# A two-layer vision tower: the embedding of the next slot in four pieces, and a first slot in three parts

### Which function is being tuned?

```python
h = _L0_tok_ref(x, W, b)                        # patches @ W + b, 768 -> 256
h = h + _L0_attn_ref(_layernorm(h), ...)        # top-25 keys by a router, softmax
h = h + _L0_ffn_ref(_layernorm(h), ...)         # 8 experts of a gate, and a shared SwiGLU
h = h + _L1_attn_ref(_layernorm(h), ...)        # scores x: x > 0: x*x + 1; -100 <= x <= 0: 1 - 0.01 x; else 0
h = h + _L1_ffn_ref(_layernorm(h), ...)         # rms norm, ternary up, gelu, rms norm, ternary down
```

### What was edited?

The first slot's patches and embedding weights are loaded, split and multiplied in three parts. In every later slot the four tiles of the next slot's embedding stand at four places of TensorE's stream instead of two, tile 0 at the end of the slot before; their statistics are taken in pairs; the split of the patches moves on ScalarE and VectorE; the transposed attention weights of tiles 2 and 3 go to four other banks; ScalarE writes all keys and the high half of the shared part. In the second half the Gram products for the rms are cut into 32-column blocks, half of them made among the up products, which have three banks in place of four; VectorE squares tiles 0 and 1 of the polynomial; the routed sums swap their operands. The core of the diff:

```diff
-        racc = sb("racc", [64, HID]); gm = sb("gm", [64, HID]); gT = sb("gT", [P, 64])
-        UP_BANKS = (4, 6, 7, 5)
-        GRAM_LAG = NF
+        racc = sb("racc", [P, 64]); gT = sb("gT", [P, 64])
+        UP_BANKS = (4, 7, 5)
+        GRAM_LAG = 4
+        TURN_BANKS = ((4, 5), (4, 5), (0, 1), (2, 3))
...
+        splits = [splits[n] for n in (0, 1, 5, 6, 2, 3, 4, 7)]
+        PARTS = 3
+        part_k = [slice(p * KP // PARTS, (p + 1) * KP // PARTS) for p in range(PARTS)]
...
-            load_patches(0)
+            for p in range(PARTS):
+                for dst, src in (raw[0], (patch, x[0, :, :, :])):
+                    sp.dma_start(dst[:, part_k[p], :], src[:, part_k[p], :]).then_inc(part_in[p], 16)
...
-            sp.wait_ge(low_w, 1)
+            sp.wait_ge(p_lo_ok, PARTS)
+            load_patches(1)
+            sp.wait_ge(low_w, PARTS)
             for dst, src in loads_wat:
...
-                    pe.wait_ge(p_hi_ok, 2 * g + 2)
-                    pe.wait_ge(p_lo_ok, 2 * g + 2)
+                    pe.wait_ge(p_hi_ok, PARTS + 2 * g)
+                    pe.wait_ge(p_lo_ok, PARTS + 2 * g)
                 for t in tiles:
-                    rows_product(PS[:, 4 + t // 2, (t % 2) * E:(t % 2 + 1) * E], (p_hi, p_lo),
+                    rows_product(PS[:, (7, 4)[t // 2], (t % 2) * E:(t % 2 + 1) * E], (p_hi, p_lo),
                                  slice(t * P, (t + 1) * P), tokW_h, slice(0, E), KP).then_inc(embed_mm, 1)
...
+                for p in range(PARTS):
+                    pe.wait_ge(high_w, p + 1)
+                    pe.wait_ge(p_hi_ok, p + 1)
+                    for t in range(TILES):
+                        part(p, t, PASSES[0:1])
+                    pe.wait_ge(low_w, p + 1)
+                    pe.wait_ge(p_lo_ok, p + 1)
+                    for t in range(TILES):
+                        m = part(p, t, PASSES[1:])
+                        if p == PARTS - 1:
+                            m.then_inc(embed_mm, 1)
...
-                if not first(g):
-                    pe.wait_ge(p_sub, TILES * g)
                 for c in range(C):
                     proj_T(c, wqkv_h, E + c * P, (x1_hi, x1_lo), k_mm)
...
 
                 if half == 0:
                     pe.wait_ge(p_exp, TILES * g + t + 1)
-                if t % 2:
-                    pe.wait_ge(pt_out, 2 * (TILES * g + t) + half - 1)
+                    if t == 2:
+                        pe.wait_ge(p_sub, TILES * g + TILES)
+                if t == 1:
+                    pe.wait_ge(pt_out, 2 * TILES * g + half + 1)
                 for hp in range(4):
                     at = (4 * half + hp) * P
-                    m = pe.transpose(PS[:, 4 + half, hp * P:(hp + 1) * P], Pm[:, t % 2, at:at + P], ident_s[:, :])
+                    m = pe.transpose(PS[:, TURN_BANKS[t][half], hp * P:(hp + 1) * P], Pm[:, t % 2, at:at + P],
+                                     ident_s[:, :])
                 m.then_inc(pt_mm, 1)
...
                 weights_T(g, 1, 1)
                 if nxt:
+                    embed(g + 1, (1,))
                     pe.wait_ge(pt_out, 2 * (TILES * g + 1) + 1)
-                    embed(g + 1, (0,))
+                    embed(g + 1, (2,))
+                    pe.wait_ge(embed_out, 2 * g + 3)
                 values(g, 1, 0)
                 values(g, 1, 1)
                 if nxt:
-                    embed(g + 1, (1, 2, 3))
-                    pe.wait_ge(embed_out, 2 * g + 3)
+                    embed(g + 1, (3,))
...
                 weights_T(g, 2, 0)
-                if not isinstance(g, int):
-                    pe.wait_ge(embed_out, 2 * g + 4)
                 weights_T(g, 2, 1)
                 values(g, 2, 0)
                 weights_T(g, 3, 0)
                 values(g, 2, 1)
                 weights_T(g, 3, 1)
-                pe.wait_ge(pt_out, 2 * (TILES * g + 3) + 1)
                 turn(0)
...
-                pe.wait_ge(hs_split, 4 * g + 4)
+                pe.wait_ge(hs_split, 2 * g + 2)
...
             A2(0)
+            pe.wait_ge(q_out, 2)
+            embed(1, (0,))
             scores(0, 0)
-            with pe.Fori(0, LAST) as i:
+            pe.wait_ge(low_w, PARTS + 6)
+            def slot_A(i, more):
                 scores(i, 1)
                 pe.wait_ge(h3_ok, 2 * i + 1)
                 attend_first(i, True)
-                attend_second(i, lambda c: transpose_chunk(i + 1, c, xn1, 4 + c, xn1_ok, xT1_mm))
+                attend_second(i, lambda c: transpose_chunk(i + 1, c, xn1, 5 - c, xn1_ok, xT1_mm))
                 A2(i + 1, lambda: turn2(i, False))
                 A4(i, False)
+                if more:
+                    embed(i + 2, (0,))
+            with pe.Fori(0, LAST - 1) as i:
+                slot_A(i, True)
+            slot_A(LAST - 1, False)
...
-                    m = pe.matmul(PS[0:64, 2, 0:HID], one_hot_w[:, k, :], wz_k[:, k, :],
+                    m = pe.matmul(PS[:, 2, 0:64], wz_k[:, k, :], one_hot_w[:, k, :],
                                   start=(k == 0), stop=(k == RB - 1))
                 m.then_inc(acc_mm, 1)
...
-                    if f == 3 and nxt:
+                    if f == 2 and nxt:
                         pe.wait_ge(Bv_out, 4 * g + 8)
-                    if f >= 4:
-                        pe.wait_ge(g_ok, NF * g + f - 3)
+                    if f >= 3:
+                        pe.wait_ge(g_ok, NF * g + f - 2)
                     for k, (part, c) in enumerate((part, c) for part in (x4_hi, x4_lo) for c in range(C)):
-                        m = pe.matmul(PS[:, UP_BANKS[f % 4], :], wup_h[:, c, f * P:(f + 1) * P], part[:, c, :],
+                        m = pe.matmul(PS[:, UP_BANKS[f % 3], :], wup_h[:, c, f * P:(f + 1) * P], part[:, c, :],
                                       start=(k == 0), stop=(k == 2 * C - 1))
                     m.then_inc(up_mm, 1)
                     if f >= GRAM_LAG:
@@ -680,19 +715,21 @@
 
                 pe.wait_ge(gl_out, NF * g + f + 1)
                 for t in range(TILES):
-                    m = pe.matmul(PS[:, 6 + t // 2, (t % 2) * E:(t % 2 + 1) * E], G_hi[:, f, t * P:(t + 1) * P],
-                                  G_both[:, f, :, t * P:(t + 1) * P], start=(f == 0 and t % 2 == 0),
-                                  stop=(f == NF - 1), skip_group_check=True)
-                    if f == NF - 1 and t % 2:
-                        m.then_inc(ss_mm, 1)
+                    for i in range(4):
+                        at = t * P + 32 * i
+                        m = pe.matmul(PS[32 * i:32 * i + 32, 6, t * 64:(t + 1) * 64], G_hi[:, f, at:at + 32],
+                                      G_both[:, f, :, at:at + 32], start=(f == 0 and t == 0), stop=(f == NF - 1),
+                                      tile_position=(0, 32 * i), skip_group_check=True)
+                if f == NF - 1:
+                    m.then_inc(ss_mm, 1)
...
             def B3_down(g, tiles):
 
                 for t in tiles:
-                    if t % 2 == 0:
-                        pe.wait_ge(msq_ok, TILES * g + t + 2)
+                    if t == 2:
+                        pe.wait_ge(msq_ok, TILES * g + TILES)
                     for k, (part, f) in enumerate((part, f) for part in (G_hi, G_lo) for f in range(NF)):
-                        m = pe.matmul(PS[:, 6 + t // 2, (t % 2) * E:(t % 2 + 1) * E],
+                        m = pe.matmul(PS[:, 7 - t // 2, (t % 2) * E:(t % 2 + 1) * E],
                                       part[:, f, t * P:(t + 1) * P], wdn_h[:, f, :],
                                       start=(k == 0), stop=(k == 2 * NF - 1))
...
+                patches()
                 for c in range(C):
...
+                keys(g, 0)
...
+            def keys(g, c):
+                act.wait_ge(k_mm, 2 * g + c + 1)
+                for e in range(2):
+                    act.activation(kM[:, c, e, :], PS[:, c, :], ACT.Identity, bias=bkp[:, c, e:e + 1],
+                                   scale=par_s[:, e:e + 1]).then_inc(k_out, 1)
...
+                for c in range(C):
+                    act.wait_ge(hs_ok, 2 * g + c + 1)
+                    act.activation(hs_hi[:, c, :], hs[:, c * TOK:(c + 1) * TOK], ACT.Copy).then_inc(hs_high, 1)
...
-                a_A2(i + 1, lambda: x4_high(i))
+                a_A2(i + 1, (lambda: high_patches(i + 2)) if more else (lambda: None), lambda: x4_high(i))
                 a_A4(i)
-                if more:
-                    high_patches(i + 2)
                 exps(i + 1, 0)
...
-                    act.activation(g32[f], PS[:, UP_BANKS[f % 4], :], ACT.Gelu).then_inc(g_ok, 1)
-                    act.wait_ge(g_ok, NF * g + f + 1)
-                    act.activation(G_hi[:, f, :], g32[f], ACT.Copy).then_inc(gh_out, 1)
+                    act.activation(g32[f], PS[:, UP_BANKS[f % 3], :], ACT.Gelu).then_inc(g_ok, 1)
                     if f < 2 and nxt:
-                        quads(g + 1, f)
                         lins(g + 1, f)
+                    if f > 0:
```

(145 more changed lines are left out.)

129 lines of the change are left out of this document (60 added, 69 removed).

### Where does the old version spend its time?

One profiled execution on the slowest core, in us unless ns is written; L12 is line 12 of the kernel. 1 busy time (PEld: TensorE's weight loads), 2 busy tenths in 40 slices (PEclk: granted clock), 3 DMA queues, 4 the chain that ended last, 5 costly groups with the idle time before them and its releaser, 6 DMA issues.

```text
span 910.7 us, 23464 instructions
## 1 busy us (share of the span) xinstructions
PE 770.1 (85%) x9831; PEld 545.5 (60%) x9831; DVE 640.8 (70%) x1443; ACT 419.9 (46%) x600; POOL 71.2 (8%) x62
## 2 busy tenths in 40 slices
PE   2769898999989898976796889898989989898966
PEld 2446665757575656655384567575866756575734
DVE  6467878777777878777598286867959676483742
ACT  3333534353535343442233563937466491745521
POOL 0000000010101010000002010000101000010000
PEclk9979999999999999995875989999999999998968
DMA  8060010101010100200000000000000000000000
GB/s 308 2 229 2 9 62 0 69 0 69 0 69 0 69 0 0 92 1 1 1 1 1 2 1 26 0 23 0 7 16 0 23 1 24 1 24 2 2 23 24
DMA packets 6779, 26.97 MB, mean 30 GB/s; under 512 B 2256, under 2 KB 3152, under 8 KB 5072
## 3 DMA queue, kind: packets, MB, share of 16 engines
q1 hardware_dynamic: 6736, 26.35, 7.8%
HBM read 22.15 MB, written 4.19 MB: 29 GB/s over the span
## 4 chain that ended last, share of the span: by engine, by line
PE 39%; issue 33%; DVE 17%; ACT 7%; POOL 2%; DMA 1%; DVEq 0%; POOLq 0%; SPq 0%; ACTq 0%
PE PS L335 8%; PE PS L695 5%; PE PS L660 3%; PE PS L637 3%; PE PS L346 2%; PE PS L325 2%; PE PS L683 2%; PE PS L673 2%; PE PS L554 2%; PE PS L631 2%; PE PS L651 2%; PE PS L307 2%; ACT w_s L955 1%; PE PS L438 1%; DVE wup_s L1468 1%
## 5 line engine op out<-in xcount | busy, mean ns | idle before, releaser
L673 PE MATMUL PS<-xT,wqkv_h 128*128 128x512 f16 x256 | 70.8, 431 | 23.9 <-ACT w_s L955 22.1
L307 PE MATMUL PS<-tokW_h,w_s 128*128 128x256 f16 x576 | 67.7, 278 | 16.3 <-DVE w_s L1311 16.3
L830 ACT ACTIVATE Pm<-Pm 128x1024 f32<-128x1024 f32 x32 | 33.9, 1058 | 83.7 <-DVE Pm L1237 83.7
L307 PEld LDWEIGHTS PS<-tokW_h,w_s 128*128 128x128 f16 x576 | 56.8, 100 | 24.1 <-issue 16.3
L1573 DVE TENSOR_TENSOR work<-w_s,work 128x512 f16<-128x512 f32 x48 | 32.5, 689 | 47.5 <-ACT work L957 47.5
L837 ACT ACTIVATE PT<-PS 128x512 f32<-128x512 f32 x64 | 37.5, 596 | 59.8 <-PE PS L428 59.8
L1030 POOL TENSOR_TENSOR rstd<-ve,mhalf 128x4 f32<-128x4 f32 x24 | 28.0, 1168 | 470.1 <-DVE ve L1146 470.1
L673 PEld LDWEIGHTS PS<-xT,wqkv_h 128*128 128x128 f16 x256 | 25.1, 107 | 64.5 <-ACT w_s L955 32.4
L325 PE MATMUL PS<-ident_s,xn 128*128 128x128 f32 x256 | 45.6, 302 | 15.5 <-DVE xn L1150 14.9
L335 PE MATMUL PS<-xT,wat_h 128*128 128x512 f16 x192 | 48.3, 414 | 7.6 <-DVE xT L1509 7.6
L695 PE MATMUL PS<-tokW_h,work 128*128 128x256 f16 x448 | 51.3, 273 | 0.5 <-DVE msq L1580 0.5
(11 more groups left out here) (243 smaller groups left out, 1643.8 us busy)
## 6 DMA issues: line engine op xcount, KB each, us to landing
work<-in_x SPq DMA_DIRECT2D x8, 1536.0 KB, 6.4
out<-H SPq DMA_DIRECT2D x8, 512.0 KB, 2.6
w_s<-in_w SPq DMA_DIRECT2D x3, 1024.0 KB, 6.9
wup_s<-in_wup SPq DMA_DIRECT2D x1, 1024.0 KB, 5.3
wdn_s<-in_wdn SPq DMA_DIRECT2D x1, 1024.0 KB, 7.3
w_s<-in_tokW SPq DMA_DIRECT2D x1, 768.0 KB, 7.5
wup_s<-in_wqkv SPq DMA_DIRECT2D x1, 768.0 KB, 8.1
wdn_s<-in_s SPq DMA_DIRECT2D x3, 256.0 KB, 6.0
```

What stands on the lines that cost most here:

```text
L307: m = pe.matmul(dst, halves_[xi][:, k, rows], w[:, wi, k, cols], start=(n == 0), stop=(n == 3 * chunks - 1))
L673: m = pe.matmul(PS[:, UP_BANKS[f % 4], :], wup_h[:, c, f * P:(f + 1) * P], part[:, c, :], start=(k == 0), stop=(k == 2 * C - 1))
```

### How long did it take before?

| what | value |
| --- | --- |
| time, median of 3 runs | 913.06 us (912.74 to 914.14) |
| the profiled execution: time, span | 912.48 us, 910.7 us |
| TensorE busy over the span | 770.1 us (85%) |
| VectorE, ScalarE, GpSimd busy | 640.8 us, 419.9 us, 71.2 us |
| TensorE busy from 189 to 240 us (about one slot of the first half) | 46.70 of 51.00 us |
| TensorE busy from 650 to 700 us (a slot of the second half) | 45.68 of 50.00 us |
| chain that ended last, by engine | TensorE 39%, issue 33%, VectorE 17%, ScalarE 7% |

### What happened to the run time?

Run time went down by 5.8%.

The changed kernel takes 861.24 us (median of 4 runs, 855.89 to 862.51) against 913.45 us of the kernel before beside it: a ratio of 0.9417, 95% interval 0.9377 to 0.9458. The profiled execution's span fell from 910.7 to 859.2 us.

A forecast was written before the change was run, and what follows sets the result against it. TensorE was taken as nearly full in both halves, its waits being what the change can win, with VectorE becoming the limit in the second. 913 - 21 - 4 - 10 - 2 = 876 us, between 861 and 889.

The forecast's parts named there:

- First half: Seven slots: one embedding tile into TensorE's idle time, low halves out, statistics in pairs; 3.0 us a slot, 21 us.
- Start: First embedding and norm: products run under the loads in three parts, then wait for the layer's other weights; 4 us.
- Second half: Eight slots: smaller Gram blocks, swapped operands and squares off ScalarE give 1.3 us each, some 10 us; most idle stays.
- Tail: End of the kernel, after the slots: 2 us gained from the same smaller blocks, swapped operands and moved squares.
- The way to a slower end: Gram products among up products wait for VectorE's low halves, 2.5 us in eight slots: 929 us; slower has chance 0.04.
- The other half of that way: Embedding tile 0 waits for its patches in front of the scores, so the seven attention slots gain nothing.

### Why was the prediction right on the side and too small in size?

The main cause of the 51.5 us: the work was put at other places of TensorE's in-order stream, so that in the first half TensorE waits less, the Gram products of the second half became cheaper, and in both halves the clock falls less often. Half of the gain (25.8 us) lies in the first half's seven slots, and the largest piece of that is one embedding tile in the wait ahead of the second scores. Its place is worth 1.98 us a slot; with the tile alone put back the kernel took 879.8 us in place of 861.2, 18.6 us more, of which 8.0 us went away again when the wait was filled with useless products and the clock stayed full.

- First half, forecast 21 us, measured 25.8. The forecast said that one tile fills the 2.18 us wait, that 3.42 us of low halves leave VectorE's chain, and that statistics in pairs free the norm. The first and the third were right: a slot fell from 48.38 to 44.75 us where the clock stayed full, of which the tile's place is 1.98 us (46.73 us with the tile back and the wait filled by useless products) and the pairs 1.05 us (45.8 us with the statistics behind the whole embedding); the other 0.6 us were not separated. The first of the seven slots gained 1.45 us only (49.86 to 48.41, with a clock of 0.90 and 0.89). The second was not borne out as a gain of its own: with tile 0 and the low halves both back the kernel took 878.3 us, no more than the 879.8 us with the tile alone, though with a fallen clock in all six later slots.
- The clock, which the forecast left out. Before the change two of the six slots after the first took 49.6 and 49.7 us, behind the same wait, with a clock of 0.55 to 0.88 over some 6 us; after it none falls. This gave about 2.6 us of the 25.8, but it makes the wait dangerous: with the tile back four slots in six fell and took 48.0 to 48.3 us in place of 46.5 to 46.7.
- Start, forecast 4 us, measured 2.9: the embedding came 9.5 us earlier, and VectorE then waited for the weights of the layer until 16.59 us. No run tested this piece by itself.
- Second half, forecast 10 us, measured 17.6. This is the step that failed: it put 1.3 us in each slot on the smaller blocks, the swapped operands and the squares together, and said that most of the idle time stays. The idle time of the seven steps stayed (36.4 and 36.9 us), but a step whose clock stayed full fell by 2.76 us (52.39 to 49.63). The Gram products alone gave 1.64 us of it (3.67 to 2.03), more than the whole term. The other 1.1 us were waits: TensorE waited 4.22 us ahead of the up, Gram and down products of that step before the change and 3.09 us after. Two of the waits before, beside 1.97 us ahead of other up products and 0.56 us ahead of the Gram products:

```profile
630.55 1.04 PE L673 MATMUL PS<-xT,wqkv_h 128*128 128x512 f16 x4 [1.19 <-ACT w_s L955]
...
644.57 3.67 PE L695 MATMUL PS<-tokW_h,work 128*128 128x256 f16 x32 [0.50 <-DVE msq L1580]
```

- Free banks, which the forecast missed, let the down products start without the mean squares. That saves the 0.50 us above; its worth shows when the squares stand on VectorE: with wide Gram products and the squares left there the wait was 2.03 us and a step took 52.10 us. The swapped operands of the routed sums, counted as a gain, gave nothing: 160 products took 18.5 us before and 18.4 after.
- The clock of the second half, left out as well. In the last four of the seven steps it was 0.97, 0.97, 0.97 and 0.90 before the change and 1.00 after, and these steps fell by 3.0 to 5.3 us, more than the 2.76 us of a step at full clock. On the other side the second step fell to 0.90 in the changed kernel's profiled run and took 53.71 us. What the clock gave on balance there no run shows by itself.
- The squares on VectorE are no mere transfer: back on ScalarE they made the kernel 11.0 us slower. In a step of that kernel the waits among the up products grew by 0.47 us, and 1.4 us came from products behind a wait of 2.06 us that ran at 0.57 of the clock; in its last four steps the clock was 0.93 to 0.97 in place of 1.00.
- Tail, forecast 2 us, measured 5.9. The last slot's down products start 10.01 us after the first up product in place of 12.28 (844.50 - 834.49, 892.33 - 880.05), as they no longer wait for all Gelus (before, the last Gelu ended at 891.43 us and the first Gram product started at 891.52), and with half of the Gram products done and small ones among them they end 8.5 us later in place of 11.5. Part of this is again the clock: behind the wait of 2.15 us it was 0.50 for 3.4 us before the change, and the first eight down products took 1.91 in place of 1.04 us. First the kernel before, then after:

```profile
880.05 9.32 PE L673 MATMUL PS<-xT,wqkv_h 128*128 128x512 f16 x32 [1.50 <-DVE xT L1566]
...
891.52 1.01 PE L683 MATMUL PS<-work 128*128 128x256 f16 x4 [2.15 <-DVE work L1573]
...
892.33 1.91 PE L709 MATMUL PS<-tokW_h,work 128*128 128x256 f16 x8
```

```profile
834.49 6.25 PE L708 MATMUL PS<-xT,wqkv_h 128*128 128x512 f16 x20 [1.50 <-DVE xT L1644]
...
844.50 3.67 PE L745 MATMUL PS<-tokW_h,work 128*128 128x256 f16 x32
```

The way to a slower end that the forecast named, Gram products that wait among the up products for VectorE behind the new squares, is real: 19.7 us over the span. It stands in place of 22.1 us in which the up products had waited for ScalarE, so it costs nothing on balance. The other half of that way, a tile 0 that waits for its patches, did not come: the wait ahead of the scores fell to 0.54 us.

### What carries over to other kernels?

Where an engine that works in order waits in the same place of every slot, look for a piece of its own later work whose inputs can be ready by then, and move what makes those inputs, even if that move gains nothing by itself. Ask what shares a bank or a buffer with the work made smaller: here the wide products put back held the banks of the next ones for 2.03 us, more than the 1.64 us that the small ones save in their own time. Where work moves from one engine to another, try it together with what it feeds: of the 2.76 us that a step had gained, the wide products alone took back 2.47 us and the squares alone 1.88. And before calling a fall of busy time less work, compare the same products before and after: here 256 equal products took 70.8 and 65.7 us, as the clock differed.

### What did the runs show of the hardware?

**Useless work made the kernel faster.** With the 2.5 us wait ahead of the second scores the granted clock fell to about a half in four of six slots; with 18 products thrown away in that wait it stayed at 1.00 in all six, and the kernel took 871.8 in place of 879.8 us. The Trainium skill, "TensorE: Matmul & The Clock Gate", Part 1, says that a gate lets through half or all of the clock's pulses by how busy TensorE has been of late; the two levels, 0.50 and 1.00, agree. The wait does not decide alone: waits of 2.18 and 2.19 us before the change were followed by a fall in two slots of six only.

**Two engines got in each other's way off the chain.** GpSimd's mask takes 1.90 us alone and about 3.27 us where VectorE makes low halves beside it. Timeline of the kernel after: the low halves and the mask of one slot, then the mask of the last slot, which has no low halves.

```profile
180.93 1.75 DVE L1355 TENSOR_TENSOR w_s<-work,w_s 128x1536 f16<-128x1536 f32 x1
181.18 3.27 POOL L1085 TENSOR_TENSOR mb<-bias,delta_s 128x1024 bf16<-128x1024 f32 x1 [9.20 <-DVE bias L1271]
...
360.37 1.90 POOL L1085 TENSOR_TENSOR mb<-bias,delta_s 128x1024 bf16<-128x1024 f32 x1 [9.59 <-DVE bias L1271]
```

With the low halves elsewhere, all masks took 1.90 us. The Trainium skill, "SBUF — State Buffer", section "SBUF: two separate sides", says that such a VectorE operation with two inputs in SBUF and a GpSimd operation that reads SBUF lock each other out, whichever starts first. The rows agree: the mask starts 0.25 us after the low halves and would end 182.68 + 1.90 - 181.18 = 3.40 us after its start, and took 3.27. It cost no time here, as no product waited for a mask in those slots.

**Swapping the operands of an fp32 product changed nothing.** 128x64 weights with 128 columns and 128x128 weights with 64 columns both took about 0.115 us each in the routed sums (18.5 and 18.4 us for 160).
